# Writing out the last stage of a four-stage routed kernel, with its statistics taken inside the attention stage and its routing steps at other tile numbers

**Trace summary.** One profiled execution on the slowest core, in us unless ns is written; L12 is line 12 of the kernel. 1 busy time (PEld: TensorE's weight loads), 2 busy tenths in 40 slices (PEclk: granted clock), 3 DMA queues, 4 the chain that ended last, 5 costly groups with the idle time before them and its releaser, 6 DMA issues.

```text
span 932.6 us, 18423 instructions
## 1 busy us (share of the span) xinstructions
PE 799.3 (86%) x5525; PEld 608.4 (65%) x5580; DVE 643.1 (69%) x1911; ACT 504.1 (54%) x972; POOL 400.3 (43%) x461
## 2 busy tenths in 40 slices
PE   3369898999994998988599899789999999987886
PEld 3358687899973787866388688545555555545564
DVE  6758564456676476868467576597888887847886
ACT  2435454567752566764266466445555555555664
POOL 6233776067102737430467730246765433441111
PEclk9999899999998899998799899899999999997888
DMA  9931488563112228112124220134544464420101
GB/s 307 352 103 60 136 254 245 196 199 103 53 35 87 58 80 300 59 35 63 40 65 135 69 48 25 56 96 132 144 141 117 125 167 130 121 59 4 30 22 34
DMA packets 96153, 104.56 MB, mean 112 GB/s; under 512 B 13401, under 2 KB 71145, under 8 KB 94780
## 3 DMA queue, kind: packets, MB, share of 16 engines
q1 hardware_dynamic: 76994, 79.72, 27.0%
q0 software_dynamic: 8608, 18.22, 7.7%
q10 hardware_dynamic: 10464, 5.51, 2.0%
HBM read 67.17 MB, written 36.23 MB: 111 GB/s over the span
## 4 chain that ended last, share of the span: by engine, by line
PE 38%; issue 14%; POOL 7%; DVE 7%; DMA 1%; ACT 1%; DVEq 0%; POOLq 0%; ACTq 0%
PE y_ps L1996 3%; PE y_ps L1909 3%; PE hid_ps L1972 3%; PE hid_ps L1973 2%; PE hid_ps L1984 2%; PE hid_ps L1894 2%; POOL xr L625 2%; PE tr_ps L2055 2%; POOL yg L633 2%; PE hid_ps L1877 2%; PE tr_ps L2027 1%; PE y_ps L290 1%; PE y_ps L1911 1%; PE hid_ps L1879 1%; PE y_ps L292 1%
## 5 line engine op out<-in xcount | busy, mean ns | idle before, releaser
L625 POOL DMA_INDIRECT xr<-b_tokens,idx_sb x70 | 66.7, 953 | 114.4 <-DVE idx_sb L901 94.1
L1120 DVE TENSOR_TENSOR hl<-hid_ps,hh 128x512 fp32r<-128x512 f32 x78 | 53.8, 690 | 69.3 <-ACT hh L1484 68.3
L1282 DVE TENSOR_REDUCE negmax<-hid_ps 128x4 f32<-128x512 f32 x128 | 85.9, 683 | 11.2 <-PE hid_ps L1973 10.5
L1783 PE MATMUL y_ps<-region,hh 128*128 x312 | 83.6, 345 | 10.7 <-DVE hl L1120 10.4
L633 POOL DMA_INDIRECT yg<-a_rows,idx_a x64 | 61.0, 954 | 50.3 <-issue 50.3
L1229 DVE TENSOR_TENSOR zb<-hid_ps,sg 128x256 f32<-128x256 f32 x70 | 29.7, 424 | 73.8 <-ACT sg L1568 51.9
L655 POOL DMA_INDIRECT yg<-b_rows,idx_b x64 | 61.0, 954 | 44.1 <-DMA b_rows<-yo 26.7
L1478 ACT ACTIVATE zb<-hid_ps 128x512 f32<-128x512 f32 x78 | 46.4, 595 | 60.5 <-PE hid_ps L1763 60.3
L1562 ACT ACTIVATE sg<-hid_ps 128x512 f32<-128x512 f32 x70 | 41.7, 596 | 67.4 <-PE hid_ps L1879 60.6
L1909 PE MATMUL y_ps<-region,hh 128*128 x280 | 75.4, 347 | 0.6 <-DVE hl L1240 0.6
L1973 PE MATMUL hid_ps<-region 128*128 128x512 f32 x128 | 75.2, 589 | 0.0
(11 more groups left out here) (338 smaller groups left out, 2420.7 us busy)
## 6 DMA issues: line engine op xcount, KB each, us to landing
region<-k_strips SPq DMA_DIRECT2D x128, 64.0 KB
region<-k_strips SPq DMA_DIRECT2D x32, 256.0 KB, 2.9
region<-hl SPq DMA_DIRECT2D x128, 64.0 KB
k_strips<-k_halves SPq DMA_DIRECT2D x24, 256.0 KB
region<-nought SPq DMA_DIRECT2D x6, 1024.0 KB
a_rows<-yo SPq DMA_DIRECT2D x20, 256.0 KB
b_rows<-yo SPq DMA_DIRECT2D x18, 256.0 KB
staged<-a_w_in SPq DMA_DIRECT2D x16, 256.0 KB, 6.2
```

What stands on the lines that cost most here:

```text
L625: g.indirect_dma_start(xr[:, q % 3, j * RB:j * RB + w], None, src, bass.IndirectOffsetOnAxis(ap=rows.bitcast(U32), axis=0)).then_inc(x_got ...
L1282: v.tensor_reduce(negmax[:, s % 2, b, :], hid_ps[b % 2][:].rearrange("p (i k) -> p i k", i=HG), AX, ALU.max, negate=True).then_inc(c_max, 1)
L1783: t.matmul(y[:, c0:c0 + 2 * P], hh[:, n % 2, cs], w2a[:, bass.ds(e * (2 * FA) + c * 2 * P, 2 * P)], start=c == 0, stop=False)
```

**Starting point.**

| | us |
|---|---|
| median of 3 runs | 939.17 (934.89 to 939.89) |
| the profiled execution, its own time | 934.4 |
| its span in the profile | 932.6 |
| PE busy | 799.3 (86%) |
| DVE busy | 643.1 (69%) |
| ACT busy | 504.1 (54%) |
| POOL busy | 400.3 (43%) |
| attention, about | 600 to 842 |
| last stage, about | 842 to 933 |

**Computes.**

```python
x = x + moe_a(layernorm(x), ctx)      # 8 experts, top 2 by logits of ctx, softmax weights: relu(x W1 + b1) W2 + b2, 512 wide
x = x + moe_b(layernorm(x))           # 16 experts in 4 groups; top 4 within the 2 groups with the best expert, by sigmoid
                                      # scores: (silu(x W1 + b1) * (x W3 + b3)) W2 + b2, 128 wide
x = x + attention(layernorm(x), ctx)  # 16 heads of 8 numbers; each row looks at the rows before it in its sequence
u = layernorm(x)
h = layernorm(u) * gamma + beta
x = x + u + 0.5 * (silu(h @ dequant(fc1) + fc1_bias) @ dequant(fc2) + fc2_bias)   # 512 wide
```

**Modification.** The last stage is no loop any more. Its statistics are taken on DVE at steps 22 to 32 of the attention, as soon as a block is final, with the powers on POOL, each block in a place of its own; only the eighth block's are taken in the last stage. PE issues the first two up-products of the next block before it finishes the down-products of this one, and ACT instead of DVE scales the result. In stage B, ACT scales four instead of two of the 128-column experts of a tile, and DVE forms the product in one instruction instead of three. Routing steps sit at earlier tile numbers, and the last tile of A's first half does its down-product and its store first. Some transfers wait longer: the load of the second half of x (now on the sync queue, behind the first gather) and the fill of k_img; the key and value projections and the weight splits sit at other steps.

```diff
-        CMB = ((7, 11, 16, 21), (7, 11, 15, 19))
-        STT = ((8, 12, 17, 22), (8, 12, 16, 20))
-        APP = ((10, 14, 19, 23), (9, 13, 17, 21))
-        FWD = ((12, 16, 21, 25), (11, 15, 19, 23))
-        LOG = ((13, 17, 22, 26), (12, 16, 20, 24))
+        CMB = ((6, 9, 13, 18), (3, 7, 11, 15))
+        STT = ((7, 10, 14, 19), (4, 8, 12, 16))
+        APP = ((11, 13, 17, 20), (7, 11, 15, 17))
+        FWD = ((13, 15, 19, 22), (9, 13, 17, 19))
+        LOG = ((14, 16, 20, 23), (10, 14, 18, 20))
         SGM, GRP, MSK, PRE, TOP, POS, WTS, HOT, EID, INV, SLT = (
-            (26, 24), (27, 25), (28, 25), (28, 26), (31, 26), (29, 28), (33, 29), (34, 30), (37, 33), (36, 32), (38, 33))
+            (23, 20), (24, 22), (25, 23), (25, 24), (28, 23), (26, 25), (30, 27), (31, 28), (34, 31), (33, 30), (35, 31))
-        KAT, VAT = [4 * i + 7 for i in range(NB)], [4 * i + 9 for i in range(NB)]
+        KAT, VAT = [4 * i + 9 for i in range(NB)], [4 * i + 11 for i in range(NB)]
+        DST = (22, 23, 25, 26, 28, 29, 32)
...
+            sp.wait_ge(x_got[0], 16 * NT)
+            for b in range(BH, NB):
+                sp.dma_start(X[:, b * BT:(b + 1) * BT].rearrange("p (t d) -> p t d", t=NT),
+                             x[b * BT:(b + 1) * BT, :].rearrange("(t p) d -> p t d", p=P)).then_inc(in_x[BH], 16)
...
+            def power_d(b):
+                pool.wait_ge(var_ready, NB + b + 1)
+                g.tensor_tensor(d_rstd[:, b], d_veps[:, b], mhalf[:], ALU.pow).then_inc(rstd_ready, 1)
...
-                ew = ESC * P
-                v.tensor_tensor(zb[:, m % 2, 0:ew], hid_ps[1 + m % 2][:, 0:ew], sg[:, m % 2, 0:ew], ALU.mult)
-                for e in range(ESC, EG):
-                    es = slice(e * P, (e + 1) * P)
-                    ins = v.scalar_tensor_tensor(zb[:, m % 2, es], hid_ps[1 + m % 2][:, es], w4[:, (QA + q) % 3, j, e:e + 1],
-                                                 sg[:, m % 2, es], op0=ALU.mult, op1=ALU.mult)
-                ins.then_inc(b_hb, 1)
+                v.tensor_tensor(zb[:, m % 2, :], hid_ps[1 + m % 2][:], sg[:, m % 2, :], ALU.mult).then_inc(b_hb, 1)
...
+            def stats_d(b):
+                for t in range(NT):
+                    ins = v.bn_stats(st[:, t, :], X[:, b * BT + t * P:b * BT + (t + 1) * P])
+                link(ins)
+                v.memset(carry[:], 0.0)
+                for t in range(NT):
+                    ins = v.bn_aggr(d_mv[:, b, t, :], st[:, t, :])
+                link(ins)
+                link(v.tensor_scalar_add(d_veps[:, b, 0, :], d_mv[:, b, :, 1], EPS))
+                v.scalar_tensor_tensor(d_veps[:, b, 1, :], d_veps[:, b, 0, :], EPS, d_mv[:, b, :, 1],
+                                       op0=ALU.mult, op1=ALU.add).then_inc(var_ready, 1)
...
+                if tau in DST:
+                    stats_d(DST.index(tau))
...
+            apply_d(0)
+            low_x(0)
+            for b in range(NB):
+                if b + 1 < NB:
+                    apply_d(b + 1)
+                low_d(b, 0)
+                residual(b)
+                low_d(b, 1)
+                if b + 1 < NB:
+                    low_x(b + 1)
+                write_back(b - 1)
+                low_d(b, 2)
+                low_d(b, 3)
+                if b == 0:
+                    eng.wait_ge(x_updated, NB + 1)
+                    stats_d(NB - 1)
+            write_back(NB - 1)
...
-                for e in range(ESC):
+                for e in range(EG):
                     es = slice(e * P, (e + 1) * P)
                     ins = a.activation(sg[:, m % 2, es], sg[:, m % 2, es], ACT.Identity, scale=w4[:, (QA + q) % 3, j, e:e + 1])
...
+            high_x(0)
+            for b in range(NB):
+                hidden(b, 0)
+                if b:
+                    halve(b - 1)
+                hidden(b, 1)
+                if b + 1 < NB:
+                    high_x(b + 1)
+                hidden(b, 2)
+                hidden(b, 3)
+            halve(NB - 1)
...
             for n in range(NA):
                 h, T = divmod(n, SA)
+                if n == SA - 1:
+                    down_a(n)
                 if n + 2 < NA:
                     up_a(n + 2)
                 if n + 1 < NA:
                     turn_a(n + 1)
-                down_a(n)
+                if n != SA - 1:
+                    down_a(n)
...
+            up_d(0, 0)
+            up_d(0, 1)
+            for b in range(NB):
+                up_d(b, 2)
+                up_d(b, 3)
+                if b + 1 < NB:
+                    eng.wait_ge(xn_ready, NB + b + 2)
+                    fwd()
+                down_d(b, 0)
+                back_d(b - 1)
+                down_d(b, 1)
+                if b + 1 < NB:
+                    up_d(b + 1, 0)
+                    up_d(b + 1, 1)
+                down_d(b, 2)
+                down_d(b, 3)
+            back_d(NB - 1)
```

More of the change, by code:

```diff
@@ L167, in build @@
         scales = yg[:, 0]
+        d_mv = rt[:, 0:NB * NT * 2].rearrange("p (b t k) -> p b t k", b=NB, t=NT)
+        d_veps, d_rstd, d_res = (rt[:, k * NB * NT * 2:(k + 1) * NB * NT * 2].rearrange("p (b k t) -> p b k t", b=NB, k=2)
+                                 for k in (1, 2, 3))
         lates = sb("lates", [P, EB + CD + 5])
@@ L171, in build @@
         v_out, wkv = flat(sg[:])[:, 0:VW], flat(sg[:])[:, VW:VW + 2 * P]
+        b2h = sb("b2h", [P, 1])
         negmax = sb("negmax", [P, 2, NT, HG])
@@ L501, in _ @@
                             lay_k(i - 1)
-                if q == GA:
+                if q == 0:
+                    sp.dma_start(k_img.rearrange("(n r) c -> n r c", r=4 * HD)[:, 3 * HD:, :],
+                                 bass.AP(c_ones.tensor, c_ones.offset, [[0, STEPS * HG], [BT, HD], [1, BT]])).then_inc(k_done, 16)
+                if q == GA + 1:
                     lay_k(NB - 1)
@@ L693, in _ @@
             gather_a(1)
+            gather_a(2)
             power(0, NB + 1)
-            gather_a(2)
             power(1, NB + 2)
@@ L755, in _ @@
                 b = (tau + 7) // SG
-                if tau % SG == 1 and 1 <= b <= NB:
+                if tau % SG == 1 and 1 <= b < NB:
                     pool.wait_ge(var_ready, C0 + b + 1)
@@ L759, in _ @@
                     pool.wait_ge(rstd_ready, C0 + b + 1)
+                for b in range(NB - 1):
+                    if tau == min(DST[b] + 1, STEPS - 1):
+                        power_d(b)
                 if -4 <= tau < 12:
@@ L764, in _ @@
                     gather_b(BH + (tau + 4) // SG, 2 * i, 2 * i + 2)
[L766 to L771, removed]
+            power_d(NB - 1)
         def ln_stats(eng, link, off):
@@ L783, in ln_stats, with ln_apply @@
                                            op0=ALU.mult, op1=ALU.add).then_inc(var_ready, 1)
-        def ln_apply(off, twice=0):
+        def ln_apply(off):
             for t in range(NT):
                 ins = nc.vector.tensor_scalar(xnt[:, t * P:(t + 1) * P], X[:, bass.ds(off + t * P, P)],
-                                              mv[:, t, 0:1], rstd[:, twice, t:t + 1], ALU.subtract, ALU.mult)
+                                              mv[:, t, 0:1], rstd[:, 0, t:t + 1], ALU.subtract, ALU.mult)
             ins.then_inc(xn_ready, 1)
[L791 to L808, removed]
         @block.vector
@@ L987, in _ @@
             best_a(0)
+            find_a(0)
             choose_a(0)
@@ L1171, in _ @@
                 h, T = divmod(n, SA)
+                q, j = group_a(n)
+                last = n == SA - 1
+                if last:
+                    rows_out(q, j, pair_of(group_a, n)[0], a_yc, pair_of(group_a, n)[0] + 1, a_y)
                 if n + 1 < NA:
                     low_a(n + 1)
-                q, j = group_a(n)
-                if ends_pair(n, SA):
+                if ends_pair(n, SA) and not last:
                     rows_out(q, j, pair_of(group_a, n)[0], a_yc, pair_of(group_a, n)[0] + 1, a_y)
@@ L1181, in _ @@
                         split_low(k)
+                for i in range(NB):
+                    if n == KAT[i] + 1:
+                        eng.wait_ge(kv_hi, i + 1)
+                        v.tensor_tensor(k_lo[i % 2], cb_ps[:], k_hi[i % 2].bitcast(F32), ALU.subtract).then_inc(kv_lo, 1)
+                    if n == VAT[i] + 1:
+                        eng.wait_ge(kv_mm, 2 * i + 2)
+                        if i:
+                            eng.wait_ge(v_st, 16 * i)
+                        dst = v_out.rearrange("p (n d) -> p n d", d=HD + 1)[:, :, 0:HD]
+                        v.tensor_copy(dst, cb_ps[:].rearrange("p (n d) -> p n d", d=HD)).then_inc(kv_lo, 1)
                 if h == 0:
@@ L1185, in _ @@
                     if T == 1:
+                        find_a(1)
+                    if T == 2:
                         choose_a(1)
-                    if T == 3:
+                    if T == 5:
                         eng.wait_ge(counted, 2)
                         tile_bases(EA, tmpa)
-                    if T == 4:
```

(163 more changed lines are left out.)

25 lines of the change are left out of this document (10 added, 15 removed).

**Predicted.** With no engine full, a ring of statistics, POOL power, normalising, transposing and splitting was taken to bound the last stage's blocks, and PE the attention. The sum was 939 - 22 + 5 - 20 = 902 us, range 884 to 921.

**Outcome.** Run time went down by 4.6%.

The changed kernel takes 894.8 us at the median (893.45 to 897.86, 4 runs), the kernel before 939.53 us (934.89 to 940.38, 4 runs). The ratio is 0.9538, with a 95% interval of 0.9498 to 0.9578: 4.6% faster. The profiled execution took 897.86 us and its span is 896.1 us, so its trace shows 36.5 us less than the trace of before (932.6), where the medians differ by 44.7: the profiled execution of before (934.4 us) was shorter than the four timed ones of its kernel, the one after the longest of its four.

A forecast was written before the change was run, and what follows sets the result against it.

The forecast's parts named there:

- The last stage, 22 us: Last stage: statistics and power leaving the ring, with the next block prepared ahead, cut 10.4 to 7.7 us a block, saving 22 us.
- The attention, 5 us dearer: Attention: seven blocks of statistics and powers move in where PE sets the pace; charged 5 us.
- The routing steps, 20 us: Between A, B and their halves: earlier routing steps win back 20 of PE's 32.6 us waiting for gathered rows of B.
- The transfers, nothing: Deferred transfers: put at nothing.
- The gate's division, nothing: The gate's division between ACT and DVE: put at nothing.
- the way to a slower kernel: Earlier combine steps make DVE and PE wait for gathers, some 4 us at each of eight blocks; slower had 0.04.

**Why the prediction was right.**

The forecast was 902 us, within 884 to 921, by a sum of 22 us less in the last stage, 5 us more in the attention, 20 us less between and inside the routed layers, and nothing from the transfers. The kernel takes 894.8 us, 44.7 us less than before. The main cause is the last stage: with the old one put back alone the kernel took 917.2 us, so it is worth 22.4 us, half of the gain. The direction and the total were right; of the terms two were not, and a third was oversized. In the traces the parts are 23.2 us less in the last stage, 7.8 less at the start, 6.4 less in the two routed layers together and 0.9 more in the attention: 36.5 us, beside a forecast sum of 37. That the sums agree so well is luck: a gain put some 13 us too high met one of 7.8 us that was put at nothing and a charge that was 4.1 us too high.

**The last stage, 22 us: right in size.** The reading was that no engine is full there and that a chain of statistics, power, normalising, transposing and splitting, with the down-products waiting for DVE's low parts, sets the 10.4 us a block. The trace before bears out the last part: PE waits 12.2 us for the low parts in the stage, while DVE shows no wait for the power. About 1 us of the 10.4 was the lower clock, which the forecast did not see: the two blocks ahead of it, at granted clocks of 0.97 and 1.00, took 9.64 and 9.39 us. The statistics taken in the attention and the new order (the next block normalised and its first up-products done ahead, the scaling on ACT) close this up to 6.68 us, with PE busy without a gap over 30 us in the middle and 1.4 us of those waits left in the stage. With the statistics put back alone the kernel took 900.8 us, with blocks 7.65 us apart, DVE full and 5.2 us of the waits; one block there took 9.99 us, where the statistics stood directly before the normalising. With the order put back alone it took 901.2 us, with blocks 7.55 us apart and 2.0 us of the waits. With both put back, without the loop, it took 912.5 us, with blocks 9.3 to 10.5 us apart and 10.2 us of the waits. So the gain needs neither part in particular: either one alone takes away more than half of the waiting, and only with both undone is it nearly all back. Writing out the loop as such brought little: the time is 0.9754 of the time before without it and 0.9756 with it, and the traces leave it 3.7 us, most of them in the last two blocks. The block became 3.7 us shorter, where 2.7 was forecast (7.7 us a block). That the total still came to 22 us is in part luck: only five of the eight blocks before took the 10.3 to 10.4 us (the others 9.64, 9.39 and 7.53), and the way from the last scores to the first write-back became 2.4 us longer.

**The attention, 5 us dearer: oversized.** It takes 219.9 us from first to last scores, 0.9 us more than before, and with the statistics put back into the last stage it takes 219.9 us as well: the statistics cost nothing there that the traces show. In a stretch of 60 us with some of them PE is busy 55.43 us and DVE 51.24, so DVE had room.

**The routing steps, 20 us: the step that failed.** The prediction took the idle time of PE before the gathered rows of B as what earlier routing steps would give back, 20 of 32.6 us in five places. The reading was wrong first: the row counts weight loads beside matmuls in the same stretches, and PE waited 20.3 us in three places, so the forecast asked for nearly all of it. (The steps that compute the index sit two to four tiles earlier, not two to five, and a few of those before them one tile later.) The steps did take away 15.6 us of that (4.7 us are left). But they moved into tiles where they wait themselves: with the old tile numbers and the old order of POOL put back the kernel took 902.1 us, so they bring 7.3 us. A's tiles became 9.8 us longer; in their second half DVE waits 3.5 us for the rows that it combines, and one such wait of 2.67 us holds PE for 3.17 us. What the rest was lost to is not settled. The gap between A and B became 6.7 us shorter and B 9.7 us. To wait for gathers issued no sooner was also what the forecast named as the way to a slower kernel, at 32 us; the waits seen are a tenth of that.

**The transfers, nothing: the other step that failed.** They were put at nothing without a reason. The trace after has the first gathered rows on PE 7.8 us earlier. The index that the gathers need is ready at the same time in both (34.25 and 34.24 us), but before, the store of the tokens landed later, while the second half of x and the fills of slots and key strips moved on the same DMA engines: 317 GB/s from 30 to 40 us, and 49 after. The kernel with the old tile numbers and POOL's old order keeps this lead, 8.4 us at the first group of B and 7.4 us at the first scores, though it holds the moved projections and weight splits too. No run put the transfers back alone, so this is read from the traces.

**The gate's division, nothing: right by the traces.** Over the last 16 of B's 70 tiles the changed kernel stays 14.4 us ahead, tile for tile, so a tile takes as long with either division.

The rest of the 44.7 us, some 7 us beyond 22.4, 7.3 and 7.8, is about the difference between medians and profiled executions (44.7 and 36.5 us) and isn't put down to a part of the change.

**What to carry to other kernels.**

Where no engine of a loop is full, look for the order in which one block's work hands over to the next: taking work out of the chain and preparing the next block ahead each gave most of the same gain, and then a full engine set the pace. Count the idle time of an engine once, where a row adds up two of its queues. Idle time before a transfer's landing is not a gain until the step that feeds it has its own inputs at the earlier place; follow what that step waits for. Price transfers that merely share the DMA engines with the first critical ones: early on they can be on the path without any instruction of theirs being there.

**What the runs showed of the hardware.**

The lower clock came in blocks in which PE waited, and cost time on top of the waits. In the changed kernel with the statistics and the order of its last stage put back as before, the same block took 9.37 us while the granted clock was 1.00 and 10.39 us two blocks later at 0.84, with the same 8.49 us of DVE. PE's waits were much the same: 1.16, 0.36 and 0.35 us in the first, 1.27, 0.36 and 0.16 us in the second. Inside the slow block, after these waits, matmuls ran at the lower of the two levels (1.2 GHz), 0.63 us long:

```profile
849.15 0.50 PE L294 MATMUL y_ps<-region 128*128 128x512 f32 x1 [1.16 <-DVE region L1410]
...
869.02 0.50 PE L294 MATMUL y_ps<-region 128*128 128x512 f32 x1 [1.27 <-DVE region L1410]
...
873.01 0.63 PE L295 MATMUL y_ps<-region 128*128 128x512 f32 x1
873.43 0.63 PE L296 MATMUL y_ps<-region 128*128 128x512 f32 x1
...
877.31 0.39 PE L294 MATMUL hid_ps<-xTh,region 128*128 128x512 f32 x1
877.54 0.40 PE L295 MATMUL hid_ps<-xTl,region 128*128 128x512 f32 x1
```

At the lower level they start 0.42 us apart, at the higher (2.4 GHz) 0.23 us. The Trainium skill, in "TensorE: Matmul & The Clock Gate" (section "Wait — 56ns, not 53.3ns?"), gives 426.7 and 215.7 ns from start to start for matmuls of 512 columns at the two levels; the trace agrees with the first and is some 0.015 us above the second. Waits alone do not tell when the clock falls: with the statistics put back alone, PE was busy 19.98 of 22.95 us at a granted clock of 1.00. In the changed kernel, where PE was busy 42.08 of the 43 us from 837 to 880 us, it was 1.00; with the old last stage put back a block took 9.40 us at 1.00 and 10.29 us at 0.83. So some 0.9 us of what the last stage gained in each block that had run at the lower clock is clock and not work.
